# Neighbourhood attention: the gate with pixels stationary, and loads, a store and half the stack copies on GpSimd's queue

## The edit

1. The gate's first product (`hide`) has the pixels stationary and `g1_w` moving, so that pixels lie on partitions; VectorE adds the bias, applies the maximum with 0 and `g2_w`, and sums over the 64 columns. The second product (`g2_w`) on TensorE is gone, and the Relu of ScalarE too.
2. A second host-made layout `xB` holds the pixels in tile order; q and hide read it (`xq`), k and v read `xT` (`xn`). Each has two buffers, where `xn` had three; `xs` has six, where it had seven.
3. GpSimd issues the loads of both, the values' store, and the stack copies of heads 2 and 3; SyncE keeps heads 0 and 1 and the windows.
4. GpSimd widens the four reciprocals of a tile to 128 columns (`rx`), and one product turns them, where four narrow ones did.

```diff
-        g2w = P.sb("g2w", [64, 1])
+        g1b, g2w = P.sb("g1b", [128, 64]), P.sb("g2w", [128, 64])
...
-        xn = P.sb("xn", [128, 3, 512])
+        xn = P.sb("xn", [128, 2, 512])
+        xq = P.sb("xq", [128, 2, 512])
...
-        gt = P.sb("gt", [64, 512])
+        gt = P.sb("gt", [128, 256])
...
+        rx = P.sb("rx", [128, 2, 128])
...
-        xs = P.sb("xs", [128, 7, 128])
+        xs = P.sb("xs", [128, 6, 128])
...
-        def stack(e, w, G, what=("q", "k"), landed=None):
...
-            to = slice(q_at if "q" in what else k_at, k_at + 1 if "k" in what else q_at + 1, k_at - q_at)
-            for h in range(4):
+            for h in heads:
                 hs = slice(32 * h, 32 * h + 32)
-                for k, (q_part, k_part) in enumerate(((0, 2), (1, 2), (0, 3))):
-                    part = slice(q_part if "q" in what else k_part, k_part + 1 if "k" in what else q_part + 1, k_part - q_part)
-                    e.dma_start(f32(kq[32 * k:32 * k + 32, h, to, :]), f32(halves[hs, part, :])).then_inc(landed or kq_in[G % 4], 16)
+                for k, which in enumerate((slice(0, 3, 2), slice(1, 3), slice(0, 4, 3))):
+                    e.dma_start(f32(kq[32 * k:32 * k + 32, h, q_at:k_at + 1:k_at - q_at, :]), f32(halves[hs, which, :])).then_inc(landed[G % 4], 16)
...
-            stack(e, w, 0)
-            keep_v(0)
-            keep_v(1)
-            stack(e, w, 1, ("q",))
-            fetch(3)
+            for G in range(2):
+                stack(e, w, G, (0, 1), kq_in)
...
                 for what, G in jobs(n):
                     if what == "q":
-                        stack(e, w, G)
-                    elif what == "v":
-                        keep_v(G)
-                    elif what == "hide" and G + 2 < NB:
-                        fetch(G + 2)
+                        stack(e, w, G, (0, 1), kq_in)
...
         def gpsimd(e):
+            def fetch_rows(G):
+                b, rb = divmod(G, 8)
+                if G >= 2:
+                    for what in ("k", "v"):
+                        full(w, (what, G - 2))
+                e.dma_start(xn[:, G % 2, :], io["xT"][b, :, 512 * rb:512 * rb + 512]).then_inc(xn_in[G % 2], 16)
+            def fetch_blocks(G):
+                b, rb = divmod(G, 8)
+                if G >= 2:
+                    for what in ("q", "hide"):
+                        full(w, (what, G - 2))
+                e.dma_start(xq[:, G % 2, :], io["xB"][b, :, 512 * rb:512 * rb + 512]).then_inc(xq_in[G % 2], 16)
+            def keep_v(G):
+                b, rb = divmod(G, 8)
+                emptied(w, ("v", G))
+                e.dma_start(vs[b, 8 * rb:8 * rb + 8].rearrange("(t r) c d -> (r c) t d", r=2), vst[:, G % 2, :].rearrange("p (t c) -> p t c", t=4)).then_inc(v_out[G % 4], 16)
...
+            def widen(n):
+                w.wait_ge(summed, n + 1)
+                if n >= 2:
+                    w.wait_ge(R_full, n - 1)
+                e.tensor_copy(rx[:, n % 2, :].rearrange("p (h c) -> p h c", h=4),
+                              st[:, n % 4, 12:16].rearrange("p (h a) -> p h a", a=1).broadcast_to([128, 4, 32])).then_inc(spread, 1)
+            for G in range(2):
+                fetch_rows(G)
+                fetch_blocks(G)
             bring(0)
-            stack(e, w, 1, ("k",), k1_in)
+            for G in range(2):
+                stack(e, w, G, (2, 3), kg_in)
+            fetch_rows(2)
+            keep_v(0)
+            keep_v(1)
+            fetch_blocks(2)
+            fetch_rows(3)
             for n in range(N + 6):
+                if 0 <= n - 3 < N:
+                    widen(n - 3)
                 if 0 <= n - 2 < N:
                     base(n - 2)
...
                     e.dma_start(x1[b, r0:r0 + 8, c0:c0 + 16, :], ys[:, (n - 5) % 3, :]).then_inc(y_out[(n - 5) % 3], 16)
                 if n + 1 < N:
                     bring(n + 1)
+                for what, G in jobs(n):
+                    if what == "q":
+                        stack(e, w, G, (2, 3), kg_in)
+                    elif what == "v":
+                        keep_v(G)
+                        if G + 2 < NB:
+                            fetch_rows(G + 2)
+                    elif what == "hide" and G + 2 < NB:
+                        fetch_blocks(G + 2)
+                if n == 0:
+                    fetch_blocks(3)
...
             w = Waits(e)
             def project(what, G):
-                s = G % 3
+                s = G % 2
...
-                if what in ("q", "k"):
-                    w.wait_ge(xn_in[s], 16 * (G // 3 + 1))
+                if what in ("q", "hide"):
+                    w.wait_ge(xq_in[s], 16 * (G // 2 + 1))
+                else:
+                    w.wait_ge(xn_in[s], 16 * (G // 2 + 1))
+                if what == "q":
                     w.wait_ge(prepared, 3)
-                    if what == "q":
-                        e.matmul(bank, wqkv[:, 0:128], blocks(xn[:, s, :]), start=True, stop=True).then_inc(done, 1)
-                    else:
-                        e.matmul(bank, wqkv[:, 128:256], xn[:, s, :], start=True, stop=True).then_inc(done, 1)
+                    e.matmul(bank, wqkv[:, 0:128], xq[:, s, :], start=True, stop=True).then_inc(done, 1)
+                elif what == "k":
+                    w.wait_ge(first, 32)
+                    e.matmul(bank, wqkv[:, 128:256], xn[:, s, :], start=True, stop=True).then_inc(done, 1)
                 elif what == "v":
-                    w.wait_ge(xn_in[s], 16 * (G // 3 + 1))
                     w.wait_ge(first, 32)
                     for k in range(4):
                         t = e.matmul(bank[:, 128 * k:128 * k + 128], xn[:, s, 128 * k:128 * k + 128], wqkv[:, 256:384], start=True, stop=True)
                     t.then_inc(done, 1)
-                elif what == "hide":
-                    w.wait_ge(xn_in[s], 16 * (G // 3 + 1))
+                else:
                     w.wait_ge(weights, 128)
-                    e.matmul(bank[0:64, :], g1w[:], blocks(xn[:, s, :]), start=True, stop=True).then_inc(done, 1)
-                else:
-                    w.wait_ge(P_free, p_use["hide", G] + 1)
                     for k in range(4):
-                        t = e.matmul(bank[:, k:k + 1], gt[:, 128 * k:128 * k + 128], g2w[:], start=True, stop=True)
+                        t = e.matmul(bank[:, 64 * k:64 * k + 64], xq[:, s, 128 * k:128 * k + 128], g1w[:], start=True, stop=True)
                     t.then_inc(done, 1)
...
-                G = opening(n + 2) if h == 0 else None
-                if G is not None:
-                    w.wait_ge(P_free, p_use["hide", G] + 1)
-                    for k in range(4):
-                        e.matmul(psT[:, 0, 384 + k:385 + k], gt[:, 128 * k:128 * k + 128], g2w[:], start=True, stop=True)
...
                 if 0 <= n - 3 < N:
                     attend(n - 3)
-                    w.wait_ge(summed, n - 2)
+                    w.wait_ge(spread, n - 2)
                     if n >= 4:
                         w.wait_ge(y_done, n - 3)
-                    for h in range(4):
-                        t = e.matmul(psF[32 * h:32 * h + 32, 0:128], st[:, (n - 3) % 4, 12 + h:13 + h].broadcast_to([128, 32]), ident[:],
-                                     start=True, stop=True, tile_position=(0, 32 * h))
-                    t.then_inc(R_full, 1)
+                    e.matmul(psF[:, 0:128], rx[:, (n - 3) % 2, :], ident[:], start=True, stop=True).then_inc(R_full, 1)
...
-                elif what == "hide":
-                    full(w, (what, G))
+                elif what == "open":
                     w.wait_ge(prepared, 4)
-                    e.activation(gt[:], psP[0:64, :], ACT.Relu, bias=cols[0:64, 3:4]).then_inc(P_free, 1)
-                elif what == "open":
-                    full(w, (what, G))
-                    e.activation(gate[:, 0, 4 * G:4 * G + 4], psP[:, 0:4], ACT.Exp, bias=cols[:, 4:5], scale=-1.0).then_inc(P_free, 1)
+                    w.wait_ge(opening_in, G + 1)
+                    e.activation(gate[:, 0, 4 * G:4 * G + 4], gate[:, 0, 4 * G:4 * G + 4], ACT.Exp, bias=cols[:, 4:5], scale=-1.0).then_inc(opened_out, 1)
...
-                            e.activation(gate[:, 0, 4 * G:4 * G + 4], psT[:, 0, 384:388], ACT.Exp, bias=cols[:, 4:5], scale=-1.0).then_inc(opened_out, 1)
+                            project("open", G)
...
+                elif what == "hide":
+                    t, per = gt[:].rearrange("p (k c) -> p k c", k=4), lambda v: v.rearrange("p (a c) -> p a c", a=1).broadcast_to([128, 4, 64])
+                    full(w, (what, G))
+                    w.wait_ge(weights, 128)
+                    e.tensor_tensor(t, bank[:, 0:256].rearrange("p (k c) -> p k c", k=4), per(g1b[:]), ALU.add).then_inc(free, 1)
+                    w.wait_ge(P_free, p_use[what, G] + 1)
+                    e.scalar_tensor_tensor(t, t, 0.0, per(g2w[:]), ALU.max, ALU.mult).then_inc(weighted, 1)
+                    w.wait_ge(weighted, G + 1)
```

(80 more changed lines are left out.)

## The computation

```python
# x: (4, 64, 64, 128) float32; 4 heads of 32; 7x7 window; first layer of four
qkv = (x @ qkv_w + qkv_b).reshape(B, H, W, 3, HEADS, HEAD_DIM)
q = qkv[..., 0, :, :] * HEAD_DIM ** (-0.5)
kk = qkv[..., 1, :, :]
v = qkv[..., 2, :, :]
...
scores = jnp.einsum('bxyhd,bxyklhd->bxyhkl', q, kwin) + bias[None]
attn = jax.nn.softmax(scores.reshape(B, H, W, HEADS, k * k), axis=-1)
...
out = jnp.einsum('bxyhkl,bxyklhd->bxyhd', attn, vwin).reshape(B, H, W, C)
attn_out = out @ proj_w + proj_b
gate = jax.nn.sigmoid(jax.nn.relu(x @ g1_w + g1_b) @ g2_w + g2_b)   # g1_w: 128 x 64, g2_w: 64 x 1
return attn_out * gate + x
```

## The kernel as it stood

| | |
|---|---|
| time, median of 3 | 4100.4 us |
| profiled execution | 4106.21 us |
| span of the profile | 4104.3 us |
| TensorE busy | 3848.4 us (94%) |
| VectorE busy | 3178.8 us (77%) |
| ScalarE busy | 2742.7 us (67%) |
| GpSimd busy | 1252.4 us (31%) |
| granted clock of TensorE, mean | 0.944 |

### Its profile

How to read it: one execution, slowest core, us unless ns; L and a number is a source line. 1 busy time by engine, 2 the same in 40 slices (tenths; PEclk the granted TensorE clock), 3 DMA queues, 4 the chain that set the end, 5 groups by cost and what they waited for, 6 DMA issues and landing times. The chain is left out here.

```text
span 4104.3 us, 73691 instructions
## 1 busy us (share of the span) xinstructions
PE 3848.4 (94%) x25466; PEld 3005.5 (73%) x25466; DVE 3178.8 (77%) x7667; ACT 2742.7 (67%) x6175; POOL 1252.4 (31%) x1311
## 2 busy tenths in 40 slices
PE   8999997999999999999999999988799995888898
PEld 5777775899888998889988899976566662333347
DVE  5888886777787777877778777759566677998885
ACT  5777775677777777767777667658643437777753
POOL 3444443000010000100001000006124467888873
PEclk8999998999999999999999999999899995777789
DMA  7766661000010000100001000013223335556557
GB/s 191 188 177 174 175 164 46 18 19 23 18 43 26 19 23 18 43 26 19 23 18 41 18 13 11 9 44 109 89 99 135 135 147 188 179 182 210 167 193 230
DMA packets 306380, 374.50 MB, mean 91 GB/s; under 512 B 41306, under 2 KB 172378, under 8 KB 305242
## 3 DMA queue, kind: packets, MB, share of 16 engines
q1 hardware_dynamic: 291754, 351.70, 27.9%
q0 software_dynamic: 12672, 17.71, 1.6%
q10 hardware_dynamic: 1584, 0.40, 0.1%
HBM read 197.00 MB, written 119.54 MB: 77 GB/s over the span
## 5 line engine op out<-in xcount | busy, mean ns | idle before, releaser
L944 ACT ACTIVATE l_ph<-l_T 128x512 fp32r<-128x512 f32 x1024 | 612.4, 598 | 547.6 <-PE l_T L849 547.6
L1061 DVE TENSOR_TENSOR l_pl<-l_T,l_ph 128x512 fp32r<-128x512 f32 x1024 | 707.6, 691 | 274.8 <-ACT l_ph L944 274.1
L1050 DVE CUSTOM_DVE_ANT_0 l_pr<-l_S,l_zero 128x512 f32<-128x512 f32 x1024 | 705.1, 689 | 74.5 <-PE l_S L772 11.7
L949 ACT ACTIVATE l_pr<-l_pr,l_st 128x512 f32<-128x512 f32 x1024 | 731.6, 714 | 1.1 <-DVE l_st L1056 1.0
L861 PE MATMUL l_O<-l_ph,l_vh 128*128 128x256 f32 x2048 | 661.7, 323 | 12.3 <-DVE l_pl L1061 12.2
L849 PE MATMUL l_T<-l_ident,l_pr 128*128 128x128 f32 x4096 | 612.8, 272 | 0.0
L849 PEld LDWEIGHTS l_T<-l_ident,l_pr 128*128 128x128 f32 x4096 | 507.7, 140 | 136.3
L862 PE MATMUL l_O<-l_ph,l_vl 128*128 128x256 f32 x2048 | 577.9, 282 | 0.0
L863 PE MATMUL l_O<-l_pl,l_vh 128*128 128x256 f32 x2048 | 577.1, 282 | 0.0
L1093 POOL TENSOR_TENSOR l_xs<-l_xs,l_bob 128x128 f32<-128x128 f32 x128 | 57.3, 461 | 1644.1 <-DMA l_xs<-x 1643.2
L770 PE MATMUL l_S<-l_kh,l_qh 128*128 128x512 f32 x1024 | 417.0, 407 | 0.5 <-DVE l_kl L1010 0.2
(11 more groups left out here) (265 smaller groups left out, 8104.7 us busy)
## 6 DMA issues: line engine op xcount, KB each, us to landing
l3b_u<-ub SPq DMA_DIRECT2D x256, 256.0 KB, 3.0
l_kq<-l_hl SPq DMA_DIRECT2D x372, 128.0 KB, 3.2
zs<-l_tmp SPq DMA_DIRECT2D x64, 256.0 KB, 2.2
ub<-l3a_u SPq DMA_DIRECT2D x32, 512.0 KB, 3.3
l3b_z<-zs SPq DMA_DIRECT2D x64, 256.0 KB, 3.5
yz<-l3b_z SPq DMA_DIRECT2D x64, 256.0 KB, 3.3
l3b_dt<-yz SPq DMA_DIRECT2D x32, 512.0 KB, 5.3
l_vg<-vs SPq DMA_DIRECT2D x256, 55.0 KB
```

The source lines that it names most:

```text
L944: e.activation(ph[:, i, :], psT[:, i, :], ACT.Copy).then_inc(p_hi, 1)
L949: e.activation(pr[:, s, es], pr[:, s, es], ACT.Exp, bias=st[:, s, 9:10], scale=SC, accum_out=st[:, s, 10 + k:11 + k]).then_inc(exped, 1)
L1050: e.tensor_tensor_reduce(pr[:, s, ks], psS[:, bk, :], zero[:].broadcast_to([128, 512]), 1.0, -3.0e38, ALU.add, ALU.max, st[:, s, kc:kc + 1 ...
L1061: e.tensor_tensor(pl[:, i, :], psT[:, i, :], f32(ph[:, i, :]), ALU.subtract).then_inc(p_lo, 1)
```

## Measured

The edit hardly moved the run time (-0.36%).

The changed kernel took 4087.3 us, median of 8 runs (4083.58 to 4092.09), where the kernel before took 4101.2 us beside it: a ratio of 0.9964, 95% interval 0.9955 to 0.9973. The ratio is worth 14.8 us of the 4101.2; the two medians differ by 13.9. The profiled execution took 4092.09 us.

The account below looks back on a forecast made before the run. The prediction took TensorE to set the attention stage's pace. It summed -31 us (second gate product) + 10 (VectorE stalls) - 8 (stack-copy waits) = -29 us, so 4072 us, 8 times in 10 between 4052 and 4094.

Parts of the forecast that it names:

- TensorE sets the pace of the attention stage: Attention stage: TensorE busy 149.53 of 150 us, VectorE about 84%, ScalarE 80%, GpSimd 50%; a four-tile group takes 18.5 us.
- The gate's second product holds TensorE for 0.98 us per group, 31 us in all: Gate on TensorE: removing the second product's eight pieces saves 0.98 us per group, some 31 us over 32 groups.
- Taking the first product's new form as even: Gate on TensorE: loading eight stationary halves costs about what two passes of 512 columns did, so no gain or loss.
- Fewer copies on SyncE give 8 us back: SyncE issues six stack copies per group fewer; 8 of the 15.3 us that scores waited for them come back.
- The extra input layout costs nothing: Loads of the second input layout: the forecast's sum has no term for their cost.
- Three passes on VectorE make 10 us of stalls: Gate sum on VectorE: 1.2 us more per group, 16.8 of 17.5 us (96%), about 0.3 us stalls per group, 10 in all.
- GpSimd is filled to 15.5 of 17.5 us per group and its widening comes just in time: GpSimd: four widenings and nine transfers on top of 9.2 us make 15.5 of 17.5 us; widening costs little.
- The way to 4115 us that the forecast named: Late GpSimd holds the R product every group, VectorE overruns: 1.5 us against 0.98 saved, about 4115 us; any slowdown had 0.08.

## Afterwards

### Why the prediction was right in direction and half off in size

The forecast was 4072 us, 29 us less, in 4052 to 4094; 4087.3 us was measured, 14.8 us less. The range held it, the size did not. The saving on TensorE had the right price and for the most part did not reach the end, what the moved stack copies give was booked too small, and the price of the second input layout was missing.

**Main cause of the measured gain.** The stack copies, which bring q and k into place for the scores, are now issued on two queues and reach TensorE sooner. Four kernels, all with the second input layout, show it, as ratios to the kernel before:

| | all stack copies on SyncE | half of them on GpSimd |
|---|---|---|
| old gate | 1.0033 | 0.9986 |
| new gate | 1.0044 | 0.9964 (the change) |

The right column has the wide R product and the moved loads and store too. With the new gate these add nothing: with the stack copies alone moved the ratio is 0.9965, and with the changed kernel's R product put back to four narrow ones 0.9962. With the old gate the stack copies were not moved alone. Down the left column the new gate buys nothing (0.0011 slower, inside the intervals). Down the right it buys 0.0022, 9 us. Across, moving the copies buys 0.0047 (19 us) with the old gate and 0.0080 (33 us) with the new. The two don't add, so a sum depends on the order: the extra load costs 13.5 us, and then the copies give 19 us and the gate 9 us, or the gate costs 4.5 us and the copies give 33 us. Both come to the measured -15.

The profiles show the same in the stretch from the first to the last tile scored, in one execution of each kernel. The other columns are read between 150 and 600 us: how long after the last part of q and k was finished SyncE had issued the group's last stack copy, how long TensorE was idle ahead of scores (for stack copies or without a named cause), and how full the rows of SyncE's queue are:

| kernel | tiles, us | last copy issued, us | TensorE idle, us | SyncE's queue |
|---|---|---|---|---|
| before | 603.5 | 12.0 | 4.3 | 95% |
| extra load alone | 603.3 | 11.1 | 7.9 | 95% |
| extra load, new gate | 611.7 | 12.5 | 31.8 | 95% |
| extra load, new gate, stack copies moved | 568.5 | 9.1 | 10.1 | 91% |
| all but the new gate | 587.7 | 5.2 | 0.0 | 87% |
| the change | 575.2 | 7.0 | 9.3 | 99% |
| the change, narrow R product | 569.7 | 5.6 | 4.7 | 92% |
| the change, one load earlier | 563.4 | 5.9 | 2.1 | 94% |

Every kernel with the copies on two queues is faster than every one without. A full queue by itself doesn't decide: in the changed kernel SyncE's queue is fuller than with the new gate and all copies on it, and TensorE is idle for 9.3 us instead of 31.8.

**TensorE sets the pace of the attention stage.** Half right, and this is the step that failed. TensorE was busy for 149.53 of 150 us, but SyncE's transfers took 18.51 us per group of 18.5 us, twelve stack copies behind one another 9.05 us of it, and the engine shares of the page don't count that. With the new gate and the extra load it needs, and nothing else changed, TensorE waited 31.8 us for stack copies between 150 and 600 us, where it had waited 4.3 us, and the kernel took 4122.5 us against 4104.9. There the waits also cost clock. After a wait of 2.95 us TensorE worked on at a granted clock of 0.50 (1.2 GHz) for about 6 us. Over the stretch that clock was granted for some 24 us, in the kernel before and the changed one for 3.4 us.

**The gate's second product holds TensorE for 0.98 us per group, 31 us in all.** The price was right: with the stack copies on two queues, a group that nothing disturbs takes 17.5 us with the new gate and 18.7 us with the old one, and 18.5 us in the kernel before. Taking the first product's new form as even was right too (33.2 us of TensorE's time, 36.1 us before). Only 9 us reached the end, and only with the stack copies moved. The changed kernel's groups spread from 17.5 to 18.9 us between 250 and 600 us, 18.15 us on average, with VectorE 93% busy (416.44 of 450 us) and GpSimd 83% (375.33 of 450 us). That these two then have no slack for a late transfer is argued, not shown.

**Fewer copies on SyncE give 8 us back.** The term was read from the 15.3 us that scores waited. The waits put down to them fell to 1.2 us, though TensorE's idle time ahead of scores fell only from 18.4 to 14.3 us, most of it now without a named cause. But moving the copies is worth 19 us with the old gate and 33 us with the new. The wait that is seen before a change doesn't bound what its cause costs once another engine gets faster. Nor did the moved transfers empty SyncE's queue: its rows fill 446 of 450 us in the changed kernel, 430 of 451 before, since each transfer there takes longer.

**The extra input layout costs nothing.** It wasn't in the sum. Alone it costs 13.5 us (4116.2 us against 4104.3), about half of it ahead of the first tile. The likely reason is that its loads share the first 30 us with bias and stack copies while the DMA engines are full (a busy share of 1.00 from 10 to 30 us in that kernel, and of 1.06 and 1.04 in the changed one). In the changed kernel the first tile is scored 4.8 us later than before. Issuing the load that TensorE waits for earlier didn't help (4086.9 us), since the wait then moved to the stack copies.

**Three passes on VectorE make 10 us of stalls.** Their length was right (1.26 us per group for 1.2). Stalls are there: ScalarE waited for VectorE's maxima 47.9 us between 150 and 600 us in the changed kernel and 25.6 to 33.7 us in the four other kernels with the new gate, against 5.0 to 5.7 us in all three with the old one. That a group of 17.5 us can hold at VectorE's 96% shows that they need not cost. How the 22 us between the gate's price and its 9 us divide stays open. Of the first to last tile the gate takes 12.5 us in the changed kernel and 18 to 24 us in the two close variants of it (569.7 and 563.4 us, against 587.7 us with the old gate), so part of the loss differs from one execution to the next.

**GpSimd is filled to 15.5 of 17.5 us per group and its widening comes just in time.** Right: 375.33 of 450 us is 15.1 us per group of 18.15 us. Without the widening, and with four narrow R products for the wide one, the kernel takes the same time (4088.9 us). GpSimd is late at times all the same: in the changed kernel's profile VectorE waited 15 times, 10.3 us in all, for stores that GpSimd issued behind stack copies. In the kernel without the widening that wait is absent and the time the same, so it isn't what holds the gain back. The way to 4115 us that the forecast named, GpSimd holding the R product in every group, did not come.

### What to carry to other kernels

Add up a queue's time per period just as an engine's busy time, and look at how long the transfers that the critical engine waits for stand behind one another: SyncE's 18.51 us of an 18.5 us group, 9.05 us of it stack copies, stood on no line of busy shares, and here the gain on TensorE was worth nothing until half of them went to another queue. Don't count on the length of a transfer on its queue to stay: with fewer transfers on SyncE each took longer, and the queue was full again. Where a change has two halves, try each alone with the same side costs, since their gains need not add: here 1.0033, 1.0044, 0.9986 and 0.9964. A second copy of an input in another layout isn't free in a kernel whose start is full of transfers.

### What the runs showed of the hardware

- The end of a stage, from GpSimd's last store to the first instruction of the next layer, takes 5.2 us before, 6.7 us where GpSimd also loads the second layout, and 9.4 to 9.6 us in all five kernels where it also issues stack copies. The 4.2 us follow GpSimd's queue; what makes them wasn't tried.
- VectorE's four-column negation (L498) takes 259 ns where it took 178 ns, and 0.31 us in the 43 cases beside GpSimd's widening and the operation behind it, while the reciprocal of the same size stays at 173 ns. Without the widening it takes 194 ns. The Trainium skill, page "SBUF — State Buffer", section "SBUF: two separate sides", says that VectorE and GpSimd share one pair of ports under an exclusive lock; the rows are in line with that, at about 0.08 us per tile, but no run tried the ports by themselves.
- GpSimd issues a stack copy in 0.54 us. On SyncE's queue one takes 0.71 us on average between 150 and 600 us before, 0.84 us once half of them are on GpSimd, and 0.88 us in the changed kernel; a window goes from 0.72 to 0.84 and 1.05 us. So the time of a transfer on a queue is no constant of its shape.
- After a wait of 2.95 us the granted clock of TensorE went from 1.00 (2.4 GHz) to 0.50 (1.2 GHz) for about 6 us, though it worked without a break again. That wait for a late transfer cost more than its length.
